# The inverse norms from an integer guess and one polynomial of the fourth degree

### What does this kernel compute?

```python
def l2norm(t):
    return t / jnp.maximum(jnp.linalg.norm(t, axis=-1, keepdims=True), 1e-12)

def attn_layer(x, Wqkv, qs, ksc, Wo):      # DEPTH 6, HEADS 16, DIM_HEAD 64, WINDOW 32
    qkv = x @ Wqkv
    q, k, v = jnp.split(qkv, 3, -1)
    ...
    q = l2norm(q) * qs
    k = l2norm(k) * ksc
    ...
    q = q * cos * scale + rotate_half(q) * sin * scale
    k = k * cos * inv + rotate_half(k) * sin * inv
    out = local_attention(q, k, v)         # a window and the one before it, masked softmax
    ...
    return out @ Wo
```

### What does the change do?

The integer guess stays. The two correction rounds after it (seven operations) are replaced by one polynomial of the fourth degree in h = x*y*y (six operations). With the floor at the head, the chain has eight operations in place of nine. The third operation, a tensor_tensor before, is now a scalar_tensor_tensor, as it takes in a constant; the fifth and sixth no longer write the guess again, and the sixth, a tensor_tensor before, is a scalar_tensor_tensor too. In half 1 the last two steps become one; in half 0 the step after `rotate_sin(s, 1)` is gone and the chain ends ahead of that rotation. GpSimd's waits go to the eighth count in place of the ninth.

```diff
 GUESS = float(0x5F3759DF)
-THIRD = 3.0 / 8.0
-ROOT_STEPS = 9
+ROOT_GAIN, ROOT_LIN = 0.7235379246925455, -1.6798719568517044
+ROOT_MIX, ROOT_QUAD, ROOT_ONE = -0.36323204596763903, 2.224270821015178, 2.462998437868363
+ROOT_STEPS = 8
...
                 if k == 1:
                     return nc.vector.tensor_scalar(y.bitcast(I32), x.bitcast(I32), -0.5, GUESS, ALU.mult, ALU.add)
-                if k in (2, 6):
+                if k == 2:
                     return nc.vector.tensor_tensor(h, x, y, ALU.mult)
                 if k == 3:
-                    return nc.vector.tensor_tensor(h, h, y, ALU.mult)
+                    return nc.vector.scalar_tensor_tensor(h, h, ROOT_GAIN, y, ALU.mult, ALU.mult)
                 if k == 4:
-                    return nc.vector.scalar_tensor_tensor(p, h, -10.0 / 3.0, h, ALU.add, ALU.mult)
+                    return nc.vector.scalar_tensor_tensor(p, h, ROOT_LIN, h, ALU.add, ALU.mult)
                 if k == 5:
-                    return nc.vector.scalar_tensor_tensor(y, p, 5.0, y, ALU.add, ALU.mult)
-                if k == 7:
-                    return nc.vector.scalar_tensor_tensor(p, h, -0.5 * THIRD ** 3, y, ALU.mult, ALU.mult)
-                return nc.vector.scalar_tensor_tensor(out, p, 1.5 * THIRD, y, ALU.add, ALU.mult)
+                    return nc.vector.scalar_tensor_tensor(h, h, ROOT_MIX, p, ALU.mult, ALU.add)
+                if k == 6:
+                    return nc.vector.scalar_tensor_tensor(p, p, ROOT_QUAD, h, ALU.add, ALU.mult)
+                return nc.vector.scalar_tensor_tensor(out, p, ROOT_ONE, y, ALU.add, ALU.mult)
...
                 normalise_channels(s - 2)
                 inverse_norms(s - 1, 1, (6,))
                 shift_channels(s - 2)
-                inverse_norms(s - 1, 1, (7, 8))
+                inverse_norms(s - 1, 1, (7,))
                 gated(s - 2, 0)
...
                 inverse_norms(s, 0, (7,))
                 rotate_sin(s, 1)
-                inverse_norms(s, 0, (8,))
```

### What did one profiled run look like?

The page is one execution under the profiler, slowest core; times in us unless marked ns, Lnnn a source line. Parts: engine busy times, 40 slices in busy tenths (PEclk is TensorE's granted clock), DMA queues, the critical chain, the costliest instruction groups (busy, mean ns, idle before and its releaser), DMA issues. The chain is left out here.

```text
span 296.7 us, 7494 instructions; the slowest of 8 cores (292.3 to 296.7 us)
## 1 busy us (share of the span) xinstructions
PE 246.2 (83%) x2573; PEld 168.9 (57%) x2596; DVE 235.8 (79%) x607; ACT 186.4 (63%) x350; POOL 164.0 (55%) x179
## 2 busy tenths in 40 slices
PE   1648798998998998998998998998998898897654
PEld 0404466655655665665665666666566576565543
DVE  4259899699699698797897897897996996997622
ACT  1344675766766865875775766767667667766613
POOL 7066647556556647648648648548458366366000
PEclk9986999999999999999999999999999999999995
DMA  6960560691600592501782303674204505105000
GB/s 117 180 218 31 126 226 9 140 269 73 144 2 3 129 291 84 124 2 39 155 282 63 93 0 73 143 269 93 51 2 111 161 2 116 28 3 129 7 0 9
DMA packets 13860, 29.67 MB, mean 100 GB/s; under 512 B 2560, under 2 KB 4864, under 8 KB 13824
## 3 DMA queue, kind: packets, MB, share of 16 engines
q1 hardware_dynamic: 13824, 29.20, 37.6%
HBM read 17.26 MB, written 0.13 MB: 59 GB/s over the span
## 5 line engine op out<-in xcount | busy, mean ns | idle before, releaser
L908 PE MATMUL proj<-wqkv,x_attn 128*128 128x512 f32 x144 | 80.6, 644 | 9.1 <-DVE rcos L664 8.4
L436 POOL TENSOR_TENSOR rcos<-rcos,rsin 128x512 f32<-128x512 f32 x24 | 30.5, 1270 | 34.6 <-DVE root_p L642 33.7
L412 POOL TENSOR_TENSOR rcos<-rcos,rsin 128x512 f32<-128x512 f32 x24 | 30.5, 1272 | 32.0 <-DVE rcos L664 32.0
L419 POOL TENSOR_TENSOR qkr<-rcos,rnorm 128x512 f32<-128x512 f32 x24 | 25.0, 1044 | 31.3 <-DVE rsin L673 15.1
L486 ACT ACTIVATE sq<-proj 128x512 f32<-128x512 f32 x48 | 28.3, 591 | 13.7 <-PE proj L908 13.7
L664 DVE TENSOR_TENSOR rcos<-proj,tables 128x512 f32<-128x512 f32 x48 | 33.0, 687 | 0.4
L982 PE MATMUL mix<-v,pT 128*32 128x128 f32 x768 | 25.9, 276 | 8.4 <-ACT pT L536 8.2
L908 PEld LDWEIGHTS proj<-wqkv,x_attn 128*128 128x128 f32 x144 | 22.3, 194 | 18.2 <-issue 14.3
L890 PE MATMUL turn<-ident,qkr 128*128 128x128 f32 x192 | 29.6, 277 | 2.8 <-POOL qkr L419 1.7
L652 DVE TENSOR_REDUCE ssum<-sq 128x8 f32<-128x512 f32 x48 | 31.5, 678 | 0.3
L556 ACT ACT_TABLE_LOAD x24 | 30.8, 1283 | 0.4
(11 more groups left out here) (96 smaller groups left out, 464.1 us busy)
## 6 DMA issues: line engine op xcount, KB each, us to landing
wqkv<-in_Wqkv_dram SPq DMA_DIRECT2D x12, 768.0 KB, 9.8
v<-vn SPq DMA_DIRECT2D x72, 128.0 KB, 2.4
wo<-in_Wo_dram SPq DMA_DIRECT2D x6, 512.0 KB, 7.1
v<-vn SPq DMA_DIRECT2D x36, 64.0 KB, 2.1
w<-in_W_dram SPq DMA_DIRECT2D x6, 341.0 KB, 6.9
w<-in_W_dram SPq DMA_DIRECT2D x6, 192.0 KB, 7.6
rotary<-in_rotary_dram SPq DMA_DIRECT2D x1, 256.0 KB, 7.9
scales<-in_k_scale_dram SPq DMA_DIRECT2D x1, 192.0 KB, 10.0
```

The lines of the kernel that those rows point to most:

```text
L412: nc.gpsimd.tensor_tensor(rcos[:, h, K], rcos[:, h, K], rsin[:, K], ALU.add).then_inc(k_added[h], 1)
L436: nc.gpsimd.tensor_tensor(rcos[:, h, Q], rcos[:, h, Q], rsin[:, Q], ALU.add).then_inc(q_added[h], 1)
L908: nc.tensor.matmul(proj_bank[b][:, :], x_attn[:, tokens(u)], wqkv[:, layer(u) % 2, h, i], start=True, stop=True).then_inc(proj_done[i][h], 1)
```

### How fast was the old version?

| what | value |
|---|---|
| time, median of 3 runs (lowest, highest) | 299.96 us (297.92, 325.94) |
| span of the profiled execution, slowest core | 296.7 us |
| spans of the 8 cores | 292.3 to 296.7 us |
| PE busy | 246.2 us (83%) |
| DVE busy | 235.8 us (79%), 607 instructions |
| ACT busy | 186.4 us (63%) |
| POOL busy | 164.0 us (55%), 179 instructions |

### Did it help?

Run time went down by 1.1%.

The changed kernel takes 296.34 us (median; 295.93 to 297.24) against 300.06 us for the kernel before. The ratio is 0.9893, with a 95% interval of 0.9862 to 0.9924: about 3.2 us faster. The two medians differ by 3.7 us, since the one of the kernel before counts a slow run of 325.94 us, which the ratio leaves out. The profiled execution, which took 297.24 us, has a span of 295.4 us on its slowest core.

The account below looks back on a forecast made before the run. TensorE, 83% busy, was taken to wait for VectorE's normalised channels. A gain of 2.4 us less half of a 2.4 us cost, about 1.2 us off 299.96, gave 298.7 us, range 295.5 to 302.5 us.

Parts of the forecast that it names:

- The path of the gain: Half 0's inverse norms come before the rotation, GpSimd's queue ends earlier, half 1's floor is not held: up to 2.4 us.
- the removed step itself: Half 1's step behind the normalised channels: four steps stay ahead of them, so its removal saves TensorE nothing directly.
- The cost: Half 1's third step, now a scalar_tensor_tensor, may be held by GpSimd: 0.2 us per stage, 2.4 us, about even odds.
- The further holds: New scalar_tensor_tensor steps in half 0 held, 0.3 us more per stage; with other losses about 306 us, over 2% slower 0.04.
- the moment of the normalised channels: Once per stage TensorE waits for VectorE's normalised channels, 1.07 us in the stage shown; when they come is what counts.
- the fourth step of half 1's chain: Ahead of the normalised channels; took 1.17 us against a median of 0.17, read as held until GpSimd's operation ended.

### Why the prediction came out right in its number, and what its steps missed

The program runs in stages of one length, and the stage is measured from one normalising of the channels (`xn`) to the next. Times within a stage are counted from its first peak reduction. The floor is the first small operation of a chain, and GpSimd's norms multiply the keys or the queries by the inverse norms.

**The main cause.** The gain is 0.27 us per stage (21.60 to 21.33 us), times 12 stages 3.2 us, of 300.06 us. It comes from half 0 alone: with the new chain only in half 0 the kernel took 295.45 us (ratio 0.989, stage 21.32 us), with it only in half 1 298.41 us (ratio 0.9986, stage 21.60 us). In half 0 the last step stood behind a 0.69 us rotation. With one step fewer the chain ends ahead of the rotation, so the inverse norms are ready earlier. GpSimd's queue then runs 0.54 us earlier (its norm of the queries ended 136.45 - 121.74 = 14.71 us into the stage, now 136.60 - 122.43 = 14.17 us), and the floor of half 1, which used to end just after that norm, takes 0.17 us in place of 0.37 us. That is 0.20 us; the vacant place in VectorE's full queue is the other 0.08 us. With the release early and a PSUM-reading operation left in that place a stage took 21.42 us, which shows the two shares by themselves: 0.18 and 0.09 us. With nine small steps in half 0 and the release behind the rotation again, a stage took 21.60 us and the floor 0.37 us; with the same nine and the release ahead of the rotation the floor took 0.16 us, but the ninth step, behind the rotation, took 0.59 us beside GpSimd's norm of the keys, and the stage 21.83 us.

**The path of the gain was forecast, and so was its main size.** The prediction had the norms of the keys start 0.8 us earlier (measured 133.18 - 121.74 = 11.44 us into the stage before, 133.09 - 122.43 = 10.66 us after: 0.78 us), GpSimd's queue end 0.5 us earlier (0.54 us), and the floor no longer held (0.20 us).

**It left out the place in the queue.** It said that the gain was up to 0.2 us per stage, 2.4 us, and gave no sum for the removed step itself, because it looked only at the step removed behind the normalised channels in half 1. That one indeed gave nothing. The step removed in half 0 stood in a stretch in which VectorE does not idle (from the rotation at 123.40 to the layer norm's variance, `veps`, at 136.40 in the stage read before), and its 0.08 us per stage is 1.0 us in all.

**The cost was not there.** The prediction charged half of 2.4 us for the third step of half 1's chain (the floor is step 0), which is now a scalar_tensor_tensor: if held, it would put `xn` off by 0.2 us. It took 0.17 us in the stages, and the time from `veps` to `xn` is 2.17 us before and after. The reasoning failed twice. The third step starts at 137.48, just ahead of GpSimd's next rotation part at 137.55; before, it was 137.06 against 137.14. So its place in time is as it was, and the margin is under 0.1 us. And the new kind of operation is no new cause of a hold: in the first stages of the kernel before a tensor_tensor with two SBUF inputs was held as well, 1.19 us until GpSimd's operation had ended (29.05 + 1.26 = 30.31):

```profile
29.05 1.26 POOL L429 TENSOR_TENSOR rsin<-q_raw,tables 128x512 f32<-128x512 f32 x1
29.16 1.19 DVE L638 TENSOR_TENSOR root_h<-floored,root 128x16 f32<-128x16 f32 x1
```

So the forecast 1.2 us (299.96 to 298.7 us) came from a gain of 2.4 us, less a cost of 1.2 us that does not exist, where 3.2 us was measured. The gain was forecast at well under half of its size, as a share was left out and a cost put in that isn't there; that the time still lies in the range of 295.5 to 302.5 us, 0.84 us inside its lower end, is in part luck and the width of the range. The further holds that the prediction feared in half 0 didn't come either: there only the fifth step is long, 0.78 us in the stage shown, before (at 131.07) and after (at 131.76).

**What bounds was read rightly.** The prediction took from the trace alone that the moment of the normalised channels counts, and that the fourth step of half 1's chain was held beside GpSimd. It called 0.17 us this step's median, but that is over both halves; in half 1 it took 1.17 us in 11 of the 12 units. Moving the normalised and shifted channels ahead of the fourth step of the changed kernel, with not one operation less, gave 290.03 us (ratio 0.9689, stage 20.84 us), and the step took 0.17 us.

The Trainium skill, in "SBUF — State Buffer", section "Who interferes with whom", says that a VectorE instruction with two SBUF inputs contends with a GpSimd instruction that reads SBUF, tensor_tensor included, and that the one that comes second blocks until the other ends. The runs agree: beside the same GpSimd operation a small step with two SBUF inputs took 0.59 us for 0.17 us, and one with a single input in PSUM took 0.17 us; the tensor_tensor above took 1.19 us. By that rule the prediction's worry about the changed kind of the third step falls away. Two SBUF inputs are not the only case with a hold here, as the floor has one and took 0.37 us.

### What carries over to other kernels?

Where VectorE and GpSimd work side by side, a small operation on SBUF can cost what its neighbour on GpSimd makes it cost: in these rows 0.17 us alone, 0.37 to 1.19 us when held. Don't only count the operations removed; see which of them stood in front of a release, and what the earlier release now runs into. The same early release brought the stage from 21.60 to 21.42 us with an operation on PSUM behind the rotation, and to 21.83 us with a small step on two SBUF inputs there. Put what the fullest engine waits for ahead of the step that is held; here that order, on top of the shorter chain, was worth more (ratio 0.9893 to 0.9689) than the shorter chain itself (1 to 0.9893).

### What was not expected?

- One leftover 128x16 step behind the rotation turned the gain into a loss (301.27 us, ratio 1.0067), because the early release itself had moved GpSimd's work beside it.
- The shifted channels (`xnT`, one SBUF input and a column of scalars) were not held beside GpSimd's rotation part in the kernel with the channels ahead of the fourth step: they started at 133.40, before its end at 133.58, and took their usual 0.29 us, while the floor, a tensor_scalar with a constant, took 0.37 us beside GpSimd's norm of the queries in the kernel before. What makes the difference wasn't tried.
- In the changed kernel GpSimd's small power operation (128x1, 0.55 us in the records, from 137.04) did not hold VectorE's two-input steps at 137.28 and 137.48; both took 0.17 us.
